# Two moves on VectorE in a software-pipelined attention kernel: a semaphore wait placed behind the row maximum, and the scaling of the heads placed ahead of the side work

## What was changed

The wait on `s_pt` moves from ahead of the first maximum to ahead of the first subtraction. `scale_heads(n - 3)` moves from the end of the step to just behind `variances`, ahead of `start_norm` and all side work. No instruction is added or removed.

```diff
@@ scores_less_max
                 most = row_max[:, u % 2].rearrange("p (s g) -> p s g", s=CHUNK)
-                if u >= 2:
-                    dve.wait_ge(s_pt, u - 1)
                 dst = prob[:, u % 2, 0:seg.columns]...
                 if seg.fine:
                     for half in range(2):
                         nc.vector.tensor_reduce(most[:, slots], src[:, slots], AX.X, ALU.max).then_inc(s_max, 1)
                         dve.wait_ge(s_max, 2 * u + half + 1)
+                        if u >= 2 and half == 0:
+                            dve.wait_ge(s_pt, u - 1)
                         nc.vector.tensor_tensor(dst[:, slots], src[:, slots], wide[:, slots], ALU.subtract).then_inc(s_sub, 1)
                 else:
                     nc.vector.tensor_reduce(most, src, AX.X, ALU.max).then_inc(s_max, 2)
                     dve.wait_ge(s_max, 2 * u + 2)
+                    if u >= 2:
+                        dve.wait_ge(s_pt, u - 1)
                     nc.vector.tensor_tensor(dst, src, wide, ALU.subtract).then_inc(s_sub, 2)
@@ unit_step
                     variances(pair_at(n, SCALE))
+                if segment_of(n - 3):
+                    scale_heads(n - 3)
                 if pair_at(n, STATS) is not None and not place_of(pair_at(n, STATS))[0].rows:
                     start_norm(pair_at(n, STATS))
...
                 synthesis_work(n - SYNTHESIS_STEP)
-
-                if segment_of(n - 3):
-                    scale_heads(n - 3)
```

## What the kernel has to compute

```python
# level 1 and 2 of a Haar transform, axial attention on each set of bands, inverse transform
for _ in range(2):
    w = dwt2(cur); hps.append(w[..., C:]); cur = w[..., :C]
cur = cur + 0.25 * axial_mhsa(cur, lp)
for l in (1, 0):
    mixed = einsum('gd,bhwdc->bhwgc', mix_w[l], hps[l])     # 3 bands mixed
    att = axial_mhsa(mixed, hp)                             # columns, then rows
    cur = idwt2(concat([cur, hps[l] + gain * att]))
# axial_mhsa, for axis in (1, 2):
X = layernorm(x); Q, K, V = X @ wq + bq, X @ wk + bk, X @ wv + bv    # 4 heads of 32
A = softmax(Q K^T / sqrt(32)); x = (A V) @ wp + bp
# second layer: moving average over 25 rows, plus a learned mix of 64 Fourier modes
out = trend(x) + irfft(einsum('bmnc,cmk->bknc', rfft(x - trend(x))[:, :64], W))
```

## The kernel as it stood

| what | value |
|---|---|
| median of 3 runs | 314.5 us (314.47 to 315.4) |
| the profiled execution | 313.96 us |
| its span on the slowest core (core 1) | 312.2 us |
| spans of the eight cores | 306.2 to 312.2 us |
| mean granted clock of PE on core 1 | 0.952 of 2.4 GHz |
| busy: PE / PEld / DVE / ACT / POOL | 84% / 73% / 72% / 60% / 46% |
| chain that ended last, by engine | PE 42%, DVE 37%, issue 7%, ACT 5% |

### Profiler output for the unedited kernel

How to read it: one execution, slowest core, us unless ns; L and a number is a source line. 1 busy time by engine, 2 the same in 40 slices (tenths; PEclk the granted TensorE clock), 3 DMA queues, 4 the chain that set the end, 5 groups by cost and what they waited for, 6 DMA issues and landing times.

```text
span 312.2 us, 11441 instructions; the slowest of 8 cores (306.2 to 312.2 us)
## 1 busy us (share of the span) xinstructions
PE 262.9 (84%) x4664; PEld 226.5 (73%) x4664; DVE 224.5 (72%) x424; ACT 188.1 (60%) x358; POOL 143.6 (46%) x230
## 2 busy tenths in 40 slices
PE   0877698797799889899999999997998988888993
PEld 0766676675587677688887777787888777767882
DVE  2899868788748786876668777574777878865672
ACT  3844546667746658656656667773568766655321
POOL 5264244655433536364553526643746564332331
PEclk9999659999969999999999999997999999799998
DMA  7950000441001010111102112221122211112213
GB/s 144 217 96 2 2 2 2 97 72 15 12 11 15 11 20 11 15 15 19 20 14 41 41 36 45 44 42 30 38 46 72 46 26 23 32 27 56 43 25 138
DMA packets 36960, 12.96 MB, mean 42 GB/s; under 512 B 32075, under 2 KB 34635, under 8 KB 36908
## 3 DMA queue, kind: packets, MB, share of 16 engines
q1 hardware_dynamic: 36620, 12.19, 20.0%
q10 hardware_dynamic: 288, 0.03, 0.1%
HBM read 6.71 MB, written 4.19 MB: 35 GB/s over the span
## 4 chain that ended last, share of the span: by engine, by line
PE 42%; DVE 37%; issue 7%; ACT 5%; DMA 3%; SPq 3%; POOL 1%; DVEq 0%; POOLq 0%; ACTq 0%
DVE row_max L798 10%; PE ps_pair L1258 9%; DVE prob L800 9%; PE ps_out L1302 8%; PE ps_score L1284 8%; PE ps_out L1349 7%; PE ps_pair L1331 6%; DVE by_head L828 4%; DVE x_var L816 3%; ACT prob L1088 2%; DMA x_rows<-in_x 2%; DVE mixed_fine L727 2%; PE ps_pair L1242 1%; PE ps_score L1411 1%; SPq L529 1%
## 5 line engine op out<-in xcount | busy, mean ns | idle before, releaser
L798 DVE TENSOR_REDUCE row_max<-ps_score 128x8 f32<-128x512 f32 x72 | 49.4, 686 | 39.3 <-PE ps_out L1302 39.0
L1284 PEld LDWEIGHTS ps_score<-z_t,q_t 32*128 32x128 f32 (+1 forms) x1664 | 49.5, 184 | 23.7 <-issue 23.3
L1258 PE MATMUL ps_pair<-z_t,w_score 128*128 128x128 f32 x384 | 59.0, 300 | 7.2 <-ACT u_t L988 6.6
L988 ACT ACTIVATE prob_t<-ps_out 128x1024 f32<-128x1024 f32 (+1 forms) x47 | 42.9, 912 | 32.1 <-PE ps_out L1302 32.0
L1284 PE MATMUL ps_score<-z_t,q_t 32*128 32x64 f32 (+2 forms) x1664 | 55.4, 273 | 8.0 <-DVE prob L800 3.7
L1349 PE MATMUL ps_out<-w_out,u_t 128*128 128x132 f32 x384 | 55.7, 291 | 3.3 <-issue 1.2
L1258 PEld LDWEIGHTS ps_pair<-z_t,w_score 128*128 128x128 f32 x384 | 49.8, 203 | 11.4 <-issue 8.8
L1349 PEld LDWEIGHTS ps_out<-w_out,u_t 128*128 128x128 f32 x384 | 50.0, 201 | 6.3 <-issue 4.3
L800 DVE TENSOR_TENSOR prob<-ps_score,row_max 128x512 f32<-128x512 f32 x72 | 49.8, 691 | 2.5
L1088 ACT ACTIVATE prob<-prob 128x1024 f32<-128x1024 f32 (+1 forms) x48 | 45.1, 940 | 8.7 <-DVE prob L800 8.5
L675 POOL TENSOR_TENSOR head_pairs<-by_head 128x256 f32<-128x256 f32 x47 | 35.0, 745 | 20.4 <-DVE by_head L828 20.1
(11 more groups left out here) (110 smaller groups left out, 293.1 us busy)
## 6 DMA issues: line engine op xcount, KB each, us to landing
x_rows<-in_x SPq DMA_DIRECT2D x8, 256.0 KB, 7.1
fine<-out_ring SPq DMA_DIRECT2D x48, 32.0 KB, 2.0
x_in<-fine SPq DMA_DIRECT2D x24, 64.0 KB, 2.5
out<-row_diffs SPq DMA_DIRECT2D x4, 256.0 KB, 2.8
x_rows<-fine_out SPq DMA_DIRECT2D x12, 64.0 KB, 2.2
fine_out<-out_ring SPq DMA_DIRECT2D x44, 16.0 KB, 1.6
coarse_rows<-low SPq DMA_DIRECT2D x4, 128.0 KB, 3.2
x_rows<-high SPq DMA_DIRECT2D x2, 256.0 KB, 4.1
```

Of the source, the lines that this page charges most:

```text
L798: nc.vector.tensor_reduce(most[:, slots], src[:, slots], AX.X, ALU.max).then_inc(s_max, 1)
L988: copy = lambda out, src, scale=1.0: nc.scalar.activation(out, src, ACT.Copy, scale=scale)
L1258: last = mm(out, w_score[:, g.weights, head], tokens, start=True, stop=True)
L1284: last = mm(ps_score[rows, s, to:to + g.length], q_t[chans, u % 2, asking], z_t[chans, p % 2, keys], start=True, stop=True)
```

## Forecast, written ahead of the run

No engine was full; VectorE and PE waiting for each other set the step, with limits through PE and ACT near. Stretch gains of 18.6 us less 2.1 for POOL gave 16.5 off, forecast 298.0 us, range 292.5 to 306.

## Timing with the edit

Change in run time: -5.5%.

The changed kernel takes 297.07 us (median of 4, 296.04 to 297.89) where the kernel before, run beside it, takes 314.49 (313.17 to 315.4). The ratio is 0.945, with a 95% interval of 0.939 to 0.951. The forecast was 298.0. The profiled execution took 297.42 us, with a span of 295.6 on its slowest core, core 4; the other cores took 288.1 to 294.9.

The account below looks back on a forecast made before the run.

Parts of the forecast that it names:

- The bound and the loop: Ahead of first maxima: VectorE waits for transposes held up by its own by_head; 0.96 us lost in a VectorE-bound step.
- This floor of 4.70: Fine steps: shortest time a step can reach, 4.6 us plus a tenth for small waits.
- The share of the two edits: First subtraction: moving the wait leaves 0.1 to 0.2 us of the 0.96; moving by_head removes that remainder.
- POOL's collisions: Side work behind by_head, beside head_pairs: about ten steps at 0.42 us, 0 to 4.2 in all, 2.1 taken.
- The wait for the outputs: Ahead of L825: a new stall of 0 to 0.4 us at a time, costed at nothing.
- Steps 9 and 10: ACT's coarse copies and PE's low clock stay; only the last maximum stops waiting for transposes: 0.7 us off 14.09.
- Steps 41 to 46: 35.00 us less 0.96 a step, with small additions for the floor and the clock: 30.0, so 5.0 off.
- The end: From step 47 on: its maximum no longer waits, then PE and DMAs set the tail; 0.5 us off.
- The signs: Maxima's idle under 15 us; steps 13, 14 at 4.6 to 4.8. Wrong if L825 waits reach a microsecond a step.
- half given back: Rival: floor of 4.9 and collisions costing 4.2 us leave a gain of 9.0, time 305.5; chance 0.22.
- renamed: Rival, whole kernel: the first subtraction waits as long as the maximum did, so 314 us; chance 0.06.
- the six falls that a slower kernel needed: Clock rival: longer PE waits ahead of the scores lower its clock, 3.3 us a fall; six give 317; chance 0.06.

Follow-up runs that it names:

- the two sets: Changed kernel and the kernel with only the wait moved, run twice beside the kernel before: 296.89 against 295.21 us, then 296.70 against 295.38.
- the wait-only kernel: Against the kernel before, only the wait on the transposes moved behind the first maximum, scale_heads left at the step's end: 295.21 us, ratio 0.944; again 295.38, 0.943.
- the kernel with both repairs: Changed kernel with the coarse synthesis put ahead of the scaling of the heads and ScalarE's side work ahead of the deviations: 291.57 us, ratio 0.931.
- its twin with the exponentials first: The kernel with both repairs (coarse synthesis and ScalarE's side work moved earlier), plus exponentials ahead of the deviations; the last and fastest kernel: 289.26 us, ratio 0.924.

## Review

### Why the prediction came out as it did

**The bound and the loop: right for the heavy steps, misread for the light ones.** VectorE and PE waited for each other, and taking the maximum out of the loop brought steps 11 to 15 from 27.0 to 23.3 (forecast 23.5), 24 to 30 from 34.9 to 32.6 (32.9), 36 to 40 to 23.8 (23.8). But the prediction put every wait of the maximum down to transposes that `by_head` had held up, and ahead of steps 19 to 41 it held up none. There the bound before the change was the loop through ScalarE, which the prediction worked out only for the time after, without the transposes. The forecasts of those steps came out since they asked only for the floor that would be left. This floor of 4.70 was taken a little high: it is 4.65.

**The share of the two edits: wrong.** The prediction said that with the wait moved and `by_head` in place the first subtraction would wait 0.1 to 0.2 us, and that the second edit takes this remainder. The wait is there, 0.20 to 0.23 in steps 42 to 45, and is paid there; in most other steps it costs nothing, as PE's floor hides it. The second edit is not a helper here: with the wait moved, its gain is nothing, and by the two sets it costs 1.3 to 1.7 us, though the intervals overlap.

**POOL's collisions: the cause right, the place half right, the size of one too small.** I allowed 2.1 us over ten steps, from `head_pairs` that follows `by_head`. Steps 41 to 46 alone lose 1.95 us (30.73 against 28.78). In steps 41 to 43 the partners are `values`, `z` and `x_square`, which follow PE's `attended`; `head_pairs` is a partner in step 44, and the only one in 45 and 46, where POOL has little else to do (core 4, step 45):

```profile
257.54 1.28 DVE L885 TENSOR_TENSOR image_coarse<-mid_coarse 64x256 f32<-64x256 f32 x2
257.70 0.84 POOL L675 TENSOR_TENSOR head_pairs<-by_head 128x256 f32<-128x256 f32 x1
```

A pair takes 1.28 to 1.61 us, so a collision costs 0.54 to 0.87 and not 0.42. The rule of the Trainium skill (SBUF — State Buffer, Who interferes with whom), which the prediction had as the worse case, was the nearer guide. Steps 42 to 44 take 5.3 us where I had 5.0 to 5.2. Of the other side work, the six `mixed_coarse` instructions went from 0.48 to 0.61 us on average and two of `bands_coarse` from 0.41 to 0.84.

**The wait for the outputs: mis-sized.** I took nothing, and at most 0.4 at a time. It is 22.5 us in 20 waits, up to 1.46 in the coarse columns, 2.31 in step 35, 3.38 behind step 47 and 3.72 in step 10; the kernel before had 11.6 in 10. Some 7 us of it is the second edit's, as the wait-only kernel has 15.9 in 15. In the coarse steps PE sets the pace and it is free. In step 6 it is not: 0.96 us of it, with the statistics and a coarse sum behind it, left that step at 5.85 us on core 4. Steps 4 to 8 gave 2.9 us by the medians instead of 4.0, and lose at least 0.5 of this to the scaling's place, by the wait-only kernel.

**Steps 9 and 10: half right.** I said the fall of the clock stays, and it does. But the earlier trace rows was one core. On the median core the stretch was 12.33 and is 12.29, so the 0.7 was not there; on three cores, where the clock had fallen a step earlier and was back at 1.00 here (11.48 us), it has even grown.

**Steps 41 to 46: 4.3 off on the slowest core, not 5.0**, and 3.4 on the median core, since core 1 alone had a fall of the clock in step 45.

**The end: wrong by bookkeeping.** I counted 0.5 from the earlier maximum of step 47, but each stretch ends at such a maximum and had it already. The attention then ends in a chain that the edits do not touch: the last scaling, two sums, issues on SyncE one behind the other, and two DMAs (core 4, part of the chain of waits):

```profile
278.58 0.43 SPq L529
...
279.06 0.43 SPq L555
...
279.99 1.52 DMA fine_out<-last_ring
...
281.57 2.69 DMA x_rows<-fine_out
```

From step 47 on it takes 31.1 to 32.7 us in the medians of every kernel of this study, and the kernels that were ahead by then took the longer times.

**The sum** came within 1 us since the errors cancel, and that it came so near is luck: 16.5 forecast, and 16.5 between the two profiled executions (313.96 and 297.42). On the slowest cores the stretches fall short of the forecast by 3.7 (1.3 in steps 4 to 8, 0.7 in 41 to 46, 0.7 at the end, 0.9 ahead of step 4, 0.1 in 31 to 35) and exceed it by 1.6 (0.9 of it in steps 9 and 10). The net 2.1 is the 2.1 that I had set aside for POOL, but only part of it is POOL's.

**The signs.** Steps 13 and 14 (4.62 and 4.79 us), the transposes' wait for `by_head` and PE's share came as said. The idle time ahead of the first maxima fell to 18.9 us and not under 15. Two signs of being wrong came in part: the wait ahead of L825 reached a microsecond in some steps, if not in each, and the pairs of the synthesis took more than 1.16 us in all six of their steps.

Of the rivals, "half given back" did not come, "renamed" is refuted by the wait-only kernel, and PE's mean granted clock rose, from 0.952 to 0.958 on the slowest core, so the six falls that a slower kernel needed did not come. Falls in one new place did, in step 6, on one to four cores of eight.

### What to carry to other kernels

Put a semaphore wait ahead of the first instruction that needs it, not ahead of the group: one misplaced wait can close a loop between two engines, or lengthen another. Here it left VectorE idle for about 0.96 us in each of some thirty steps, and some 17 us of that came back before PE's own work set the step. When a step is reordered, ask which instruction of another engine is released at the moment the moved work now starts. An engine's side work belongs where that engine waits anyway, ahead of the work that others wait for: one such move on ScalarE, with no arithmetic changed, gave 3.4 us.

### What the runs showed that I had not expected

Steps 34 and 35 have two lengths, in every kernel and between cores of one execution: about 9.4 us in both steps together, or 11.2 to 15.0. The long form has PE standing in the middle of the scores, with no releaser that the profile shows, and then running at its low clock (core 0 of the kernel with both repairs):

```profile
196.02 0.87 PE L1285 MATMUL ps_score<-z_t,q_t 32*64 32x32 f32 x30 [2.01 <-issue]
196.82 0.69 PE L1303 MATMUL ps_out<-wide_in,prob 64*128 64x64 f32 x8
197.44 2.07 PE L1259 MATMUL ps_pair<-z_t,w_score 128*128 128x128 f32 x8
```

The queries take 2.07 us where they otherwise take 1.13. In that kernel six of eight cores had it, in its twin with the exponentials first three of eight, in the changed kernel four of eight. Since the time is that of the slowest core, one such core is enough to add some 3.8 us. What holds PE there stayed open, and so did how much of the last kernel's 2.3 us is its order and how much is these cores.
